# Products with V behind the transposes and projections in an even slot's first step, and ACT's exponential ahead of its copy

## The edit

On TensorE, in the first step of an even slot, the order was scores, products with V, transposes, projections; it is now transposes, scores, projections, products with V. All other steps keep their order. On ACT, in the same step, the exponential stood behind the copy of the transposes and now stands ahead of it; the copy still waits for the products, whose operand it overwrites.

```diff
@@ pe_slot
-                if turns and not closes:
+                if turns:
                     pe_turn(eng, b, r)
                 if (attends and r + LEAD < STEPS) or (has_next and r + LEAD >= STEPS):
                     pe_scores(eng, b, r + LEAD)
+                for task, c in work[j]:
+                    pe_chunk(eng, b, task, c, kind, kind_before)
                 if closes:
                     pe_pv(eng, b, u // 2 - 1)
-                if turns and closes:
-                    pe_turn(eng, b, r)
-                for task, c in work[j]:
-                    pe_chunk(eng, b, task, c, kind, kind_before)
@@ act_slot
                 r = HG * u + j
+                e = r + EXP_LEAD
+                exps = e >= 0 and ((attends and e < STEPS) or (has_next and e >= STEPS))
+                behind_pv = u % 2 == 0 and j == 0
+                if exps and behind_pv:
+                    act_exp_step(eng, b, e)
                 if attends and r >= 0 and j != DVE_TURNED:
                     wait(eng, pe["turn"], b, STEPS, r + 1)
-                    if u % 2 == 0 and j == 0:
+                    if behind_pv:
                         wait(eng, pe["pv"], b, PAIRS, u // 2)
                     eng.activation(pt[:, j, :, (u % 2) * P:(u % 2 + 1) * P],
                                    t_bank[r % 2][:, :].rearrange("p (m n) -> p m n", m=NT),
                                    ACT.Copy).then_inc(act_pt, 1)
-                e = r + EXP_LEAD
-                if e >= 0 and ((attends and e < STEPS) or (has_next and e >= STEPS)):
+                if exps and not behind_pv:
                     act_exp_step(eng, b, e)
```

## What the kernel has to compute

```python
def _L0_gnn_ref(x, spatial_encoding, edge_encoding, Wq, Wk, Wv, Wo):   # both encodings are adj
    q, k, v = (split_heads(x @ W.T) for W in (Wq, Wk, Wv))             # 16 heads of 32
    bias = (spatial_encoding + edge_encoding)[:, None]
    a = jnp.einsum('bhnd,bhmd->bhnm', q, k) * scale + bias
    row_nonzero = jnp.any(a != 0, axis=-1, keepdims=True)
    a = jnp.where(row_nonzero, a, -jnp.inf)
    p = jax.nn.softmax(a, axis=-1)
    p = jnp.where(jnp.isnan(p), 0.0, p)
    o = jnp.einsum('bhnm,bhmd->bhnd', p, v)
    return o.transpose(0, 2, 1, 3).reshape(B, N, D) @ Wo.T

x = _layernorm(x + _L0_gnn_ref(x, adj, adj, Wq, Wk, Wv, Wo), axis=-1)
x = _layernorm(x + _L1_gnn_ref(x, adj, ...), axis=-1)   # route, x @ expert, adj @ support, batch norm, relu
```

## Baseline

| What | Value |
|---|---|
| time, median of 3 runs | 2643.57 us (2643.29 to 2645.0) |
| profiled execution: own time / span in the profile | 2645.42 us / 2643.6 us |
| TensorE matmul busy | 2248.8 us, 85% of the span |
| VectorE (DVE) busy | 1791.4 us, 68% |
| GpSimd (POOL) busy | 1695.0 us, 64% |
| ScalarE (ACT) busy | 1564.7 us, 59% |
| mean granted clock of TensorE | 0.933 of full |
| chain that ended last | PE 63%, DVE 16%, issue 8%, POOL 5%, ACT 4% |

### One profiled run, no edit

The page is one execution under the profiler, slowest core; times in us unless marked ns, Lnnn a source line. Parts: engine busy times, 40 slices in busy tenths (PEclk is TensorE's granted clock), DMA queues, the critical chain, the costliest instruction groups (busy, mean ns, idle before and its releaser), DMA issues.

```text
span 2643.6 us, 49110 instructions
## 1 busy us (share of the span) xinstructions
PE 2248.8 (85%) x14496; PEld 1743.0 (66%) x14496; DVE 1791.4 (68%) x4607; ACT 1564.7 (59%) x3664; POOL 1695.0 (64%) x3148
## 2 busy tenths in 40 slices
PE   3678898999989898989999898989899998987443
PEld 2556676777767676767777676767677776755332
DVE  2575767677676867676766768576777667674588
ACT  0466666666666666666666666656666666653232
POOL 0678777777767777777777677777777776771000
PEclk8789999999999999999999999999999999988755
DMA  6487473755646474737566464747465564622697
GB/s 214 143 252 234 125 243 114 216 152 175 188 151 196 133 225 125 243 113 213 154 177 187 152 195 132 228 120 246 116 203 157 182 183 149 190 81 96 223 340 247
DMA packets 215346, 476.82 MB, mean 180 GB/s; under 512 B 40944, under 2 KB 49136, under 8 KB 208304
## 3 DMA queue, kind: packets, MB, share of 16 engines
q1 hardware_dynamic: 215088, 473.74, 58.3%
HBM read 272.25 MB, written 67.11 MB: 128 GB/s over the span
## 4 chain that ended last, share of the span: by engine, by line
PE 63%; DVE 16%; issue 8%; POOL 5%; ACT 4%; SPq 3%; DMA 2%; DVEq 0%; ACTq 0%; POOLq 0%
PE t_bank L346 13%; PE p_bank L259 12%; PE p_bank L260 11%; PE p_bank L261 11%; PE o_bank L365 8%; PE s_bank L329 6%; POOL fold L670 2%; DVE att L491 2%; SPq L697 2%; DVE ln_raw L1049 2%; POOL fold L672 1%; ACT att L421 1%; DVE x_lo L554 1%; POOL fold L677 1%; DVE xt L554 1%
## 5 line engine op out<-in xcount | busy, mean ns | idle before, releaser
L670 POOL TENSOR_TENSOR fold<-att 128x256 f32<-128x256 f32 x1024 | 769.3, 751 | 536.2 <-DVE nmax L491 448.4
L491 DVE CUSTOM_DVE_ANT_0 att<-s_bank,adj_t 128x512 f32<-128x512 f32 x1024 | 695.4, 683 | 421.2 <-PE s_bank L329 420.6
L421 ACT ACTIVATE att<-att,nmax 128x512 f32<-128x512 f32 x1024 | 736.7, 720 | 116.0 <-POOL fold L670 101.8
L464 ACT ACTIVATE pt<-t_bank 128x512 f32<-128x512 f32 x768 | 457.2, 595 | 498.4 <-PE t_bank L346 494.3
L346 PE MATMUL t_bank<-ident,att 128*128 128x128 f32 x4096 | 634.4, 279 | 15.8 <-DVE pt L500 8.5
L346 PEld LDWEIGHTS t_bank<-ident,att 128*128 128x128 f32 x4096 | 506.3, 143 | 198.3 <-issue 80.2
L329 PE MATMUL s_bank<-k_stack,q_stack 128*128 128x512 f32 x1024 | 490.4, 480 | 70.8 <-DVE nmax L491 70.0
L672 POOL TENSOR_TENSOR fold<-fold 128x128 f32<-128x128 f32 x1024 | 492.0, 480 | 80.3
L677 POOL TENSOR_TENSOR fold<-fold 128x64 f32<-128x64 f32 x1024 | 355.4, 347 | 80.3
L365 PE MATMUL o_bank<-pt,v 128*32 128x256 f32 x4096 | 255.0, 390 | 50.0 <-issue 38.6
L329 PEld LDWEIGHTS s_bank<-k_stack,q_stack 128*128 128x128 f32 x1024 | 199.3, 195 | 98.6 <-DVE nmax L491 93.4
(11 more groups left out here) (157 smaller groups left out, 3647.8 us busy)
## 6 DMA issues: line engine op xcount, KB each, us to landing
q_stack<-qk_t SPq DMA_DIRECT2D x1024, 64.0 KB, 3.1
k_stack<-qk_t SPq DMA_DIRECT2D x1024, 64.0 KB, 2.0
qk_w<-qk_split SPq DMA_DIRECT2D x123, 512.0 KB, 5.0
slot_a<-vo_split SPq DMA_DIRECT2D x16, 2048.0 KB, 9.5
slot_a<-expert_split SPq DMA_DIRECT2D x16, 2048.0 KB, 8.1
slot_b<-vo_split SPq DMA_DIRECT2D x15, 2048.0 KB, 8.1
stage<-in_xT SPq DMA_DIRECT2D x16, 1024.0 KB, 5.7
adj_t<-in_adj SPq DMA_DIRECT2D x64, 256.0 KB, 7.7
```

Source lines behind the costliest of these rows:

```text
L421: eng.activation(att[:, u % 4, j, :], att[:, u % 4, j, :], ACT.Exp, bias=nmax[:, u % 4, j:j + 1], scale=-1.0, accum_out=rsum[:, u % 4, j:j ...
L464: eng.activation(pt[:, j, :, (u % 2) * P:(u % 2 + 1) * P], t_bank[r % 2][:, :].rearrange("p (m n) -> p m n", m=NT), ACT.Copy).then_inc(act ...
L491: eng.tensor_tensor_reduce(out=att[:, u % 4, j, :], in0=s_bank[r % 2][:, :], in1=adj_t[:, t, :], scale=-2.0, scalar=3.0e38, op0=ALU.add, o ...
L670: eng.tensor_tensor(fold1[:, :], a[:, 0:256], a[:, 256:512], ALU.add).then_inc(pool_fold1, 1)
```

## Expected

The prediction took TensorE's in-order queue to set the pace where the change acts: about 0.45 us at 127 groups, at most 57 us, less a fifth, leaves 46 us saved. Likeliest 2598 us, range 2576 to 2628.

## On the chip

Run time went down by 1.4%.

| | before | after |
|---|---|---|
| time, median of 4 runs | 2644.28 us (2643.29 to 2645.52) | 2606.99 us (2606.53 to 2608.4) |
| profiled execution: own time / span | 2645.42 / 2643.6 us | 2607.4 / 2605.6 us |
| TensorE matmul busy | 2248.8 us, 85% | 2246.6 us, 86% |
| VectorE busy | 1791.4 us, 68% | 1794.4 us, 69% |
| ScalarE busy | 1564.7 us, 59% | 1563.0 us, 60% |

The kernel is faster by 37.3 us, a ratio of 0.986 (0.9845 to 0.9875). No engine does less: the busy times stand within 6 us of before. TensorE's share of the chain is larger, since less of it is waiting. The granted clock isn't the cause: it averages 0.933 before and 0.935 after in the profiled executions, and the fastest execution after, 2606.53 us, had 0.933 too. (The median of before is of four runs here, of which three are those shown above.)

A forecast was written before the change was run, and what follows sets the result against it.

The forecast's parts named there:

- TensorE waits for DVE's copy, and independent work covers it: First step of even slots: products with V stop for DVE's copy; this step's transposes (0.41 us) and projections cover it.
- About 0.45 us at each boundary: Ahead of the products with V: stall per group, after allowing some 0.2 us for the two weight transposes.
- 127 boundaries, so at most 57 us: Groups of products with V that have work to put ahead: 127, each nearer 0.45 us, giving the upper limit of gain.
- A fifth is waited out at the next wait for DVE: Savings partly lost at TensorE's once-a-graph waits for xt (65.1 us in all) and x_lo (31.1 us), leaving 46 us.
- ACT's exponential goes into time in which ACT would wait: On ACT, the exponential goes ahead of the copy of this step's transposes, into waiting time; no size given.
- The strongest way to the other side, a late ACT that costs TensorE 0.6 us at each boundary: After products, ACT's late copy and bank readouts make TensorE wait 0.6 instead of 0.45 us: 127 losses of 0.15, 2663 us.

## Looking back

### Why the prediction was right in the time and partly wrong in the sum

The main cause of the result: TensorE no longer stands still ahead of the products with V. The idle time there fell from 50.0 to 6.6 us, and the kernel got 37.3 us faster (2644.28 to 2606.99 us). That this was a wait for the copies that make the products' operands, in most slots DVE's, is shown by a run in which DVE alone makes its copy earlier and TensorE keeps its order: 23.2 us faster. And 20 of the 37 us are there only because ACT's exponential was moved along: with TensorE's new order alone the kernel took 2626.92 us.

- *TensorE waits for DVE's copy, and independent work covers it*: right. In the boundary looked at, the copy ends 1.3 us ahead of the products after the change. How much is covered decides the gain: with only the transposes ahead of the products, and the projections behind, the kernel took 2621.23 us.
- *About 0.45 us at each boundary*: mis-sized. In the slot looked at, the products began 0.66 us after the two weight transposes ahead of them, and I took 0.2 us for these two by halving the distance of four. Without a wait the products follow the two by 0.31 us, so that the wait in that slot was 0.35 us of the 0.66.
- *127 boundaries, so at most 57 us*: this step failed. The waits are not alike. In a graph the idle time ahead of the products was 0.36, 0.33, 0.29 and 0.54 us in slots 0 to 6, 1.51 us in slot 8, and nothing in slots 10, 12 and 14. With the change in slots 10, 12 and 14 alone the time was 2641.59 us (ratio 0.999, 0.9981 to 1.0), with the change in slot 8 alone 2627.06 us, 16.9 us faster. Three of eight boundaries gave nothing and one gave more than half, 1.38 of 2.39 us a graph. The list of waits had it on show: 38.6 us in 51 waits "issue", so 0.76 us each and not 0.45, the longest 2.2; with the waits put down to DVE's copy and to ACT's V there were 83 and not 127. That the product came out near, 57 us where 50.0 were marked, was luck: too many boundaries made up for one that was three times as long as thought.
- Why slot 8 is different: the wait there is the end of a chain DVE, ACT, DVE, and not of the copy alone. In the graph looked at, ACT's queue had stood 6.76 us for DVE's normalized x. Then it worked without a pause, and reached the high part of a projection 5.39 us later, 1.13 us after TensorE had finished it. DVE stood 1.73 us for this part, and its copy is queued behind the low part and the logits. How long TensorE then waits depends on how early it arrives. After its wait for xt in slot 7 its granted clock was 0.50, and the wait in slot 8 varied from 0.80 to 2.23 us between graphs, while slots 6 to 9 together took from 41.68 to 41.99 us in 13 graphs of 14. This chain is read from the traces; no run changed DVE's normalization.
- *A fifth is waited out at the next wait for DVE*: about right, by another wait than the two that I named. 3.03 us a graph of idle time fell to 0.25, that is 2.78 us less, and 2.39 us of it came through, 14% short. The waits for xt (65.1, now 64.8 us) and x_lo (31.1, now 31.0) are the same; it is the scores' wait for DVE's logits in the first step of slot 7 that grew, from 1.45 to 1.84 us a graph.
- *ACT's exponential goes into time in which ACT would wait*: right, but I gave it no price, and it is worth 20 us. The copy that ACT makes in this step waits for the products. With TensorE's order alone ACT stood 415.0 us in all for it, and everything in its queue came later, the exponential first; with the exponential ahead it is 267.6 us. In a slot 2 the late ACT made DVE's next copy late, and TensorE's transposes waited 0.42 us for it. By itself, ACT's new order gives nothing: 2643.73 us, a ratio of 1.0 (0.999 to 1.0009).
- *The strongest way to the other side, a late ACT that costs TensorE 0.6 us at each boundary*: the mechanism is there, but it is smaller and takes another path. Of the change as a whole it leaves little: the transposes' wait for ACT went from 7.0 to 9.4 us. Without ACT's half it eats 20 of the 37 us, largely by way of DVE: the transposes' wait for DVE's copy rises to 15.9 us and the scores' wait for its logits to 84.7, against 11.3 for ACT's copy.

What stays open: the 1.4 us between the sum by slots (35.9 us) and the measured gain, and 0.28 us a graph in slots 6 to 9, which take 40.63 us with the change in slot 8 alone and 40.35 with the whole change. I didn't take that apart.

### What to carry to other kernels

A wait that recurs at every turn of a loop is not the same at every turn: count it by place in the loop, before multiplying one instance by the number of turns, and look at several turns of the same place: where the engine's own pace varies, two neighbouring stretches can trade time while their sum stands still. Where an engine's queue runs in order, put independent work ahead of the instruction that waits, as much as the longest of its waits and not the typical one. And look at who waits for the instruction that you move back: whatever in another engine's queue stands behind such a wait, and doesn't need it, has to be moved ahead of it in the same change, or a good part of the gain is lost.

### What the runs showed of the hardware

A group of 32 matmuls with 32 columns of weights each and 256 columns moved takes 1.86 us from its start to the next instruction's start, 58 ns each, in both kernels, at a granted clock of 1.00. At half clock one such group took 3.55 us. The four transposes that follow it take 0.41 us from start to start, against 0.35 in other steps, so each return from these products costs TensorE 0.06 us that its idle time doesn't show.

The idle time marked in brackets is smaller than the wait: ahead of one group of products in the kernel before 0.29 us was marked, where by starts the wait was 0.35. The Trainium skill, "Perfetto Trace Analysis", section "Tensor Engine Instruction (MATMUL, LD_WEIGHTS)", says that the end of a matmul in the profile is an estimate and not observed. This agrees with the trace in that matmuls 0.39 us long start 0.23 us apart; the distance between starts is the better measure.
